# A wavelet and splat convolution kernel: other orders of work on all engines, and one reduction across partitions by TensorE instead of by transfers

## What was changed

The sums of pair 0's moments are formed by two TensorE products with a 0/1 matrix `select`, which GpSimd builds at the start, and VectorE copies them out of PSUM; pair 1 keeps its four transfers. The transfers of the gelu results are issued by SyncE instead of ScalarE. The Haar sums of tile 2 are done by GpSimd, no longer by VectorE. The rest are other positions in the orders of work. Cut to its core:

```diff
+        bank_mom = bank_tr[0][:, 0:PB * MOM]
...
-                      {3: 0, 4: 1, 5: 2, 7: 3, 8: 4}, {}]
-        TURN_WEIGHTS = (2, 10)
-        MERGE_WEIGHTS = (2, 14)
+                      {3: 0, 4: 1, 5: 2, 8: 3, 9: 4}, {}]
+        TURN_WEIGHTS = (2, 11)
+        FIRST_TURNS = 4
+        SUM_MOMENTS = (2, 6)
+        MERGE_WEIGHTS = (2, 17)
...
-        HI_AFTER = {2: [(0, 0)], 3: [(0, 1), (0, 2)], 4: [(0, 3)], 5: [(0, 4)],
+        HI_AFTER = {2: [(0, 0)], 3: [(0, 1)], 5: [(0, 2)], 6: [(0, 3)], 7: [(0, 4)],
...
-        LO_AFTER = {5: [(0, 0), (0, 1), (0, 2)], 6: [(0, 3)], 7: [(0, 4)],
+        LO_AFTER = {5: [(0, 1)], 6: [(0, 2)], 7: [(0, 3)], 8: [(0, 4)],
# SyncE
+            def activations_in(b, pieces=range(4)):
+                n = quarter(b)
+                for g in pieces:
+                    sp.wait_ge(gelu_done, FREE + NC * b + (n * (g + 1) - 1) // CR + 1)
+                    if b >= 2 and g == 0:
+                        sp.wait_ge(k1_done, b - 1)
+                    sp.dma_start(piece(yp[b % 2], b)[g:P:4],
+                                 y[b % 2][:, n * g * PATCH:n * (g + 1) * PATCH]).then_inc(yp_in[b], 16)
...
             subbands(0)
-            moments(0)
             subbands(1)
+            activations_in(0, range(1))
             subbands(2)
-            moments(1)
+            activations_in(0, range(1, 2))
+            moments()
+            activations_in(0, range(2, 3))
             subbands(3)
+            activations_in(0, range(3, 4))
             residual_in(0)
             residual_in(1)
+            activations_in(1)
             low_residual_in()
-            for b in range(B):
+            activations_in(2)
+            for b in range(B - 2):
                 store(b)
-                if b + 2 < B:
-                    residual_in(b + 2)
+                residual_in(b + 2)
+            activations_in(3)
+            store(B - 2)
+            store(B - 1)
# GpSimd
             def sums(t, h0, h1):
-                pool.wait_ge(x1_done, 2 * (t + 1))
+                pool.wait_ge(merged, len(W_BANKS))
+                pool.wait_ge(x1_done, 2 * TILES)
...
+            halves = ident.rearrange("p (b c n) -> p b c n", b=PB, n=2)
+            pool.tensor_tensor(select[:, :, :].rearrange("p b (c g) -> p b c g", g=4),
+                               halves[:, :, :, 0:1].to_broadcast([P, PB, C, 4]),
+                               halves[:, :, :, 1:2].to_broadcast([P, PB, C, 4]), ALU.add).then_inc(select_done, 1)
...
+            sums(2, 0, PATCH)
             sums(3, 0, PATCH)
# ScalarE
             tap0(1)
+            gelu(0, range(1))
             squares(2, 1)
+            gelu(0, range(1, 2))
             squares(3, 0)
-            gelu_back(0, range(1))
             squares(3, 1)
-            gelu_back(0, range(1, 5))
+            gelu(0, range(2, 5))
+            depthwise_hi(1)
             normalise_subbands(2)
-            depthwise_hi(1)
+            gelu(0, range(5, NC))
             tap0(2)
-            gelu_back(0, range(5, NC))
+            gelu(1, range(1))
             normalise_subbands(3)
-            gelu_back(1, range(5))
+            gelu(1, range(1, 5))
             depthwise_hi(2)
+            gelu(1, range(5, NC))
             tap0(3)
-            gelu_back(1, range(5, NC))
-            gelu_back(2, range(5))
+            gelu(2, range(5))
             depthwise_hi(3)
-            gelu_back(2, range(5, NC))
-            gelu_back(3, range(NC))
+            gelu(2, range(5, NC))
+            gelu(3, range(NC))
# TensorE
+            def moments():
+                ...
+                for b in range(PB):
+                    last = pe.matmul(bank_mom[:, MOM * b:MOM * (b + 1)], select[:, b, :], mom[:, 0:MOM],
+                                     start=True, stop=True, skip_group_check=True)
+                last.then_inc(mom_sum, 1)
...
-            for m in range(TB):
+            for m in range(FIRST_TURNS):
                 turn(0, m)
...
+                    if t == 0 and 0 <= n - 2 < TB - FIRST_TURNS:
+                        turn(0, FIRST_TURNS + n - 2)
# VectorE
             residual(1, 0)
+            pixels_lo(2, range(2))
             sums(1, 0)
-            pixels_lo(2)
+            pixels_lo(2, range(2, TB))
...
             sums(1, 1)
+            dve.wait_ge(mom_sum, 1)
+            dve.tensor_copy(rmom, bank_mom).then_inc(mom_read, 1)
             pixels_lo(3, range(1, 3))
+            image_moments(0)
             full_weights()
-            image_moments(0)
             pixels_lo(3, range(3, TB))
             residual(2, 0)
-            depthwise(0, {4: [weights_lo]})
+            depthwise(0, {5: [weights_lo]})
...
             residual(2, 1)
-            sums(2, 0)
             residual(3, 0)
-            sums(2, 1)
             residual(3, 1)
             depthwise(1, {5: [lambda: image_moments(1)]})
...
-            result(0)
             depthwise(3, {})
             last_tap(3)
             depthwise_lo(3)
-            for b in range(1, B):
+            for b in range(B):
                 result(b)
```

More of the change, by code:

```diff
@@ L151, in splat_wavelet_kernel @@
         swap = sb("swap", [P, P])
+        select = sb("select", [P, PB, P])
         def view(names):
@@ L163, in splat_wavelet_kernel @@
          cscale, omax, omx, romx, espl, first_sum, first_negm) = view(
-            [3 * CH, 2 * CH, CH, 72, 4, 16, PAIRS * MOM, B * 2 * MOM, PB * MOM, 12 * PAIRS] + 12 * [1])
+            [3 * CH, 2 * CH, CH, 72, 4, 16, PAIRS * MOM, PB * 2 * MOM, PB * MOM, 12 * PAIRS] + 12 * [1])
         STATS = SP // 6
@@ L255, in splat_wavelet_kernel @@
         mv_done, mv_partner = sem("mv_done"), sem("mv_partner")
-        swap_done = sem("swap_done")
+        swap_done, select_done = sem("swap_done"), sem("select_done")
         first_count, first_step, first_sq = sem("first_count"), sem("first_step"), sem("first_sq")
@@ L266, in splat_wavelet_kernel @@
         ht_in = [sem(f"subbands_in{b}") for b in range(B)]
-        mom_in = [sem(f"mom_in{q}") for q in range(PAIRS)]
+        mom_in, mom_sum, mom_read = sem("mom_in"), sem("mom_sum"), sem("mom_read")
         negm_done = sem("negm_done")
@@ L440, in _ @@
             sp.dma_start(x_sb[:, 1, :], xv[1]).then_inc(x_in[2], 16)
-            def moments(q):
+            def moments():
+                q = 1
                 sp.wait_ge(sq_done, 2 * NG * (q + 1))
@@ L446, in moments @@
                 sp.wait_ge(negm_done, q + 1)
-                for b in range(PB * q, PB * (q + 1)):
+                for b in range(PB):
                     for n in range(2):
@@ L450, in moments @@
                                       half_of(mom, b, n)[:, MOM * q:MOM * (q + 1)].unsqueeze(1).to_broadcast([32, 4, MOM])
-                                      ).then_inc(mom_in[q], 16)
+                                      ).then_inc(mom_in, 16)
             def subbands(t):
@@ L764, in gelu @@
                     ins.then_inc(gelu_done, 1)
[L766 to L778, removed]
             for n in range(CH):
@@ L798, in _ @@
                 pixels_hi(2, m)
-                if m == 1:
+                if m == 2:
                     normalise(1, 1)
@@ L880, in turn @@
                     pe.wait_ge(xh_act, t + 1)
+                if at == (TILES - 1) * TB + 3:
+                    pe.wait_ge(mom_read, 1)
                 if turns_before(at):
@@ L917, in splat, with moments @@
                         last.then_inc(splat_done, 1)
+            def moments():
+                pe.wait_ge(sq_done, 2 * NG)
+                pe.wait_ge(x1_done, 4)
+                pe.wait_ge(negm_done, 1)
+                pe.wait_ge(select_done, 1)
+                pe.wait_ge(xt_lo_done, (TILES - 1) * TB + 1)
+                for b in range(PB):
+                    last = pe.matmul(bank_mom[:, MOM * b:MOM * (b + 1)], select[:, b, :], mom[:, 0:MOM],
+                                     start=True, stop=True, skip_group_check=True)
+                last.then_inc(mom_sum, 1)
             def weights():
@@ L952, in _ @@
                         exchange(1)
+                    if (t, n) == SUM_MOMENTS:
+                        moments()
                     if (t, n) == TURN_WEIGHTS:
@@ L1067, in sums @@
                 link(row_sums(dve, t, h0, h1))
[L1068 to L1071, removed]
                 ins = column_sums(dve, t, h0, h1)
@@ L1122, in image_moments @@
                 var, total, d = (gn2[:, 12 * q + 2 * n:12 * q + 2 * n + 2] for n in (0, 1, 5))
-                dve.wait_ge(mom_in[q], 64)
-                two = gmom[:, 2 * PB * MOM * q:2 * PB * MOM * (q + 1)].rearrange("p (b n m) -> p b n m", b=PB, n=2)
                 both = rmom.rearrange("p (b m) -> p b m", b=PB)
-                link(dve.tensor_tensor(both, two[:, :, 0], two[:, :, 1], ALU.add))
+                if q:
+                    dve.wait_ge(mom_in, 64)
+                    two = gmom.rearrange("p (b n m) -> p b n m", b=PB, n=2)
```

(5 more changed lines are left out.)

## What the kernel has to compute

```python
def _gn(v, G=32, eps=1e-05):                    # v: [4, 32, 96, 96], one group per channel
    g = v.reshape(B_, G, C_ // G, H_, W_)
    ...
x = x + _L0_conv_ref(_gn(x), L0_conv_sigma_x, L0_conv_sigma_y, L0_conv_opacity)
x = x + _L1_conv_ref(_gn(x), L1_conv_dw_w, L1_conv_dw_b, L1_conv_pw_w, L1_conv_pw_b, L1_conv_cv_w, L1_conv_cv_b)
...
# L0: each 48x48 patch is a sum of 2304 Gaussian images, weighted by its pixels
out = jnp.einsum('bpc,phw->bchw', weighted, kt)
out = jnp.clip(out, 0.0, 1.0)
...
# L1: Haar transform (4*32 channels of 48x48), three convolutions, gelu, inverse transform
t = _conv2d(t, dw_w, dw_b, groups=C4, pad=1)
t = _conv2d(t, pw_w, pw_b, groups=1, pad=0)
t = _conv2d(t, cv_w, cv_b, groups=1, pad=1)
t = jax.nn.gelu(t, approximate=False)
```

## Where the time went without the edit

| what | us |
|---|---|
| median of three executions | 251.97 |
| the profiled execution, its time | 249.19 |
| its span in the profile | 247.1 |
| TensorE busy with products | 201.9 (82%) |
| VectorE busy | 207.2 (84%) |
| ScalarE busy | 129.4 (52%) |
| GpSimd busy | 92.6 (37%) |

### One profiled run, no edit

How to read it: one execution, slowest core, us unless ns; L and a number is a source line. 1 busy time by engine, 2 the same in 40 slices (tenths; PEclk the granted TensorE clock), 3 DMA queues, 4 the chain that set the end, 5 groups by cost and what they waited for, 6 DMA issues and landing times.

```text
span 247.1 us, 3696 instructions
## 1 busy us (share of the span) xinstructions
PE 201.9 (82%) x1416; PEld 139.8 (57%) x1416; DVE 207.2 (84%) x262; ACT 129.4 (52%) x266; POOL 92.6 (37%) x69
## 2 busy tenths in 40 slices
PE   0102597899987998599999499879999899999992
PEld 0002476768865886388875266536665566666660
DVE  1798799999798974999999999989979999920825
ACT  2614696560874738741559922884339521833121
POOL 0755679750490025000002924204920393059100
PEclk9999999999997999799999799999999999999997
DMA  6980000000006044000002559969301870165434
GB/s 204 389 348 23 0 0 4 0 3 0 15 0 181 24 89 107 0 3 0 3 1 59 132 120 253 230 172 117 87 26 46 286 182 33 48 263 119 189 146 96
DMA packets 12467, 24.68 MB, mean 100 GB/s; under 512 B 6163, under 2 KB 7205, under 8 KB 11301
## 3 DMA queue, kind: packets, MB, share of 16 engines
q1 hardware_dynamic: 9188, 19.57, 28.8%
q10 hardware_dynamic: 3264, 4.93, 6.2%
HBM read 6.15 MB, written 4.72 MB: 44 GB/s over the span
## 4 chain that ended last, share of the span: by engine, by line
PE 43%; ACT 14%; issue 2%; DVE 1%; ACTq 1%; DVEq 0%
PE bank L972 33%; PE bank L912 8%; ACT bank L737 4%; ACT kt L762 3%; ACT acc L737 1%; PE bank L934 1%; ACT cst L711 1%; DVE x_sb L1189 1%; ACT u_hi L747 1%; ACT xt_u L747 1%; PE bank L939 1%; ACT xh_t L723 1%; ACT L762 1%; ACT r_sb L696 0%; ACTq L777 0%
## 5 line engine op out<-in xcount | busy, mean ns | idle before, releaser
L912 PE MATMUL bank<-kt,xt_u 128*128 128x280 f16 (+14 forms) x648 | 76.5, 278 | 1.3 <-DVE kt L1041 1.3
L912 PEld LDWEIGHTS bank<-kt,xt_u 128*128 128x128 f16 x648 | 60.3, 100 | 14.9 <-POOL kt L554 1.8
L1136 DVE SCALAR_TENSOR_TENSOR bank<-xh_t,dwc,bank 128x2304 f32<-128x2304 f32 (+2 forms) x42 | 65.3, 1592 | 1.8 <-ACT bank L737 1.1
L762 ACT ACTIVATE kt<-bank,cbias,small 128x8 f32<-128x8 f32 (+5 forms) x96 | 33.6, 436 | 50.0 <-PE bank L972 49.3
L972 PE MATMUL bank<-u_hi,cv_t 128*128 128x376 f16 (+2 forms) x216 | 53.6, 329 | 4.8 <-ACT kt L762 4.8
L972 PE MATMUL bank<-xt_u,cv_t 128*128 128x376 f16 (+2 forms) x324 | 52.5, 324 | 2.4 <-ACT kt L762 1.8
L972 PEld LDWEIGHTS bank<-xt_u,cv_t 128*128 128x128 f16 x324 | 31.6, 98 | 23.2 <-issue 3.1
L972 PE MATMUL bank<-kt,cv_t 128*128 128x376 f16 (+2 forms) x108 | 35.6, 330 | 0.0
L972 PEld LDWEIGHTS bank<-u_hi,cv_t 128*128 128x128 f16 x216 | 21.4, 99 | 19.6 <-issue 6.6
L696 ACT ACTIVATE r_sb<-bank,small 128x480 f32<-128x480 f32 (+1 forms) x20 | 12.0, 638 | 24.0 <-PE bank L912 24.0
L1136 DVE SCALAR_TENSOR_TENSOR acc<-xh_t,dwc,acc 128x2304 f32<-128x2304 f32 (+2 forms) x14 | 21.8, 1588 | 2.2 <-ACT acc L737 2.0
(11 more groups left out here) (126 smaller groups left out, 246.6 us busy)
## 6 DMA issues: line engine op xcount, KB each, us to landing
ht<-hp SPq DMA_DIRECT2D x16, 288.0 KB, 5.0
kt<-kt ACTq DMA_DIRECT2D x12, 288.0 KB, 3.9
r_sb<-x_sb SPq DMA_DIRECT2D x3, 1152.0 KB, 10.4
out_dram<-r_sb SPq DMA_DIRECT2D x3, 1152.0 KB, 4.2
x_sb<-in_x_dram SPq DMA_DIRECT2D x2, 1152.0 KB, 8.8
x_sb<-in_x_dram SPq DMA_DIRECT2D x1, 2304.0 KB, 15.3
u_hi<-in_L_conv_cv_w_dram SPq DMA_DIRECT2D x1, 576.0 KB, 11.7
x_sb<-x_sb SPq DMA_DIRECT2D x2, 288.0 KB, 6.7
```

The costliest lines, as they stand in the source:

```text
L762: ins = act.activation(yv[:, h0:h1, c0:c1], ov_[:, h0:h1, c0:c1], ACT.Gelu, bias=cbias[:, 3 * k + m:3 * k + m + 1], scale=cscale)
L912: last = pe.matmul(o[:, lo - r0:hi - r0, c0:c1], xt[:, xs, t % 2, n, :], src[:, lo - ROWS[a][0]:hi - ROWS[a][0], :], start=(first and (xs, ...
L1136: return dve.scalar_tensor_tensor(rows, tap_in(b, t)[:, g0:g1], tap_w(t), rows, ALU.mult, ALU.add)
```

## Expected

TensorE's splats were taken to set the pace up to 127 us, then the last convolution to 240 us; 252.0 - 4.5 + 1 = 248.5, with a little of the gelu waits won 248.0 us, range 243.5 to 252.0.

## On the chip

Change in run time: +2.1%.

The changed kernel takes 254.58 us (median of four executions, 253.2 to 255.47); the kernel before, run beside it, 251.03 us (248.14 to 252.16). The ratio is 1.021 with a 95% interval of 1.011 to 1.032: slower by about 2%. The profiled execution took 254.61 us, its span is 252.8 us.

The account below looks back on a forecast made before the run.

Parts of the forecast that it names:

- The convolution starts 4.5 us earlier: Before the last convolution: shorter TensorE waits for split pixels and copied weights start it about 4.5 us earlier.
- Image 1's moments come too late for VectorE, 4.5 us of wait: In the last convolution: pair 1's moments land 21.4 us after its start, VectorE asks at 16.9 and waits 4.5 us.
- The convolution as a whole becomes no shorter: Last convolution: gains inside it are given back, image 1 starting 32.3 us after its start against 31.8 before.
- The tail loses 1 us: At the end: result(0) comes after the last taps, GpSimd's sums of images 1 and 2 queue behind it, 1 us lost.
- The other side: Tail: gelu transfers in SyncE's order delay residual loads and last inverse sums, 6 us instead of 1, 253 us; slower 0.10.

## Review

### Why the prediction was wrong

The prediction was 248.0 us, a gain of 1.6%, with a range up to 252.0; measured were 254.58 us against 251.03, a loss of 2.1% in the ratio. In the timelines the forecast's parts were 4.5 us won before the last convolution, nothing lost in it and 1 us lost in the tail behind it; they came out as 6.3 won, 5.1 lost and 6.6 lost.

The main cause of the measured loss lies in two places that the new fixed orders made. The larger is the tail: result(0), VectorE's last step for image 0, moved behind image 3's taps, which held GpSimd's sums of image 1 for 21.7 us; image 1's result on VectorE then ran beside GpSimd's sums and took 7.5 us instead of 2.6; and in SyncE's program the gelu transfers of image 3 stood behind a residual transfer that waits for image 1's store. VectorE's last sums began 7.5 us after TensorE's first product for them, instead of 0.8. Putting result(0) back ahead of the taps cut this to 2.5 us and, where the moments had already been moved, the time from 253.3 to 249.15 us; putting the gelu transfers ahead of the residual cut it to 0.8, and the time from 245.71 to 242.41 (1.8 us of this in the profiled spans). The other is image 1 of the convolution, for which TensorE waited 10.1 us and then lost 2.5 us at the lower clock: pair 1's moments, which VectorE works up amid image 1's taps, landed 6.6 us after it asked, and behind that wait lay a second one, GpSimd's Haar sums, which hold VectorE's small operations. With the transfers in time, and then the operations after tap 7, TensorE's wait fell to 8.4 and to 3.75 us, the time by 2.6 us (251.79 to 249.15) and by 3.4 us (249.15 to 245.71, across two chips; 2.5 us by the ratios to the kernel before on each). With all of these orders mended the change is a gain: 242.41 us, 2.4% under the 247.71 and 249.24 us of the kernel before on that chip.

Point by point:

- **The convolution starts 4.5 us earlier.** It started 6.3 us earlier in the profiled execution, and 2.6 to 6.7 us in those of the variants. The two waits of TensorE, 2.7 us for split pixels and 3.5 us before the merge of the weights, were gone, the second wholly, where I had expected 1 us of it to stay. With them went the lower clock behind them, which no term had: 27 splat products that took 4.38 us took 3.16, the six of the merge 2.21 instead of 3.62 (granted clock 0.94 from 101 to 127 us before, 1.00 from 101 to 120 us after). The wait of 2.3 us that the moments' products have for ScalarE's squares was not foreseen.
- **Image 1's moments come too late for VectorE, 4.5 us of wait.** Right in mechanism, too small in size: 6.64 us. I had let VectorE, GpSimd and SyncE all move with TensorE's start. But VectorE came to splitting image 0's result into its two float16 parts only 2.7 us earlier (119.08 instead of 121.77), so its residual sums ended late against the start of the convolution: GpSimd began 5.7 us after that start, the moments landed 25.4 us after it instead of 21.4, and VectorE began image 1's taps 5.5 us after it instead of 3.5. That GpSimd's sums of tile 3 would run beside VectorE's work on the moments I had not seen; with the transfers in time it cost 4.6 us.
- **The convolution as a whole becomes no shorter.** It became longer, from 113.3 to 118.4 us from its first product to the first one of the inverse: the failing step here is that an earlier start is kept. Image 1 began 36.3 us after the convolution's start, not 32.3: 1.9 us for VectorE's later taps and 2.1 us for its longer wait; and the 2.5 us at the lower clock behind TensorE's wait stood in no term. With the splat part of the change alone and the old orders behind it, a start 4.7 us earlier became 1.5 us at the inverse, and 0.5% in time (ratio 0.995, 0.989 to 1.001), since VectorE, which split image 0 only 1.0 us earlier, sets the start of image 1. It has no time to catch up: an image's 14 taps (22.0 us), its split (2.9) and one result (2.6) on VectorE are 27.5 us in the kernel before, where TensorE needs 26.4 us for an image.
- **The tail loses 1 us.** It lost 6.6 us (7.5 instead of 0.8 us between TensorE's first product of the inverse and VectorE's last sums), and this is the step that turned a gain into a loss: up to the inverse the changed kernel was still 1.2 us ahead, at the end of the span 5.7 us behind. I had seen the second sums queue behind result(0), but had let the rest of the chain run at the pace of GpSimd. In fact it went by VectorE's result(1), store of image 1, residual of image 3, gelu transfers of image 3, VectorE's result(3), one after the other, since SyncE issues in program order. That result(1) would meet GpSimd's sums and take 7.46 us instead of 2.62 was in no term either; it did so in both profiles with result(0) behind image 3's taps and in none of those with it ahead.
- **The other side.** I had named a tail that grows by 6 us, with 253 us, because gelu transfers in SyncE's order hold up the residual loads and the last sums. The size is what happened; the holding was the other way round, the store and the residual load held the gelu transfers. A time slower by over 1% had been given a chance of 0.10.

The Trainium skill, "SBUF — State Buffer", section "SBUF: two separate sides", says that VectorE and GpSimd share one pair of ports, which whoever starts first keeps for its whole instruction, and that a VectorE instruction with two inputs in SBUF is subject to that. The trace agrees: the operations with two SBUF inputs ran 1.23, 1.84 and 2.03 us, each to the end of a GpSimd instruction, while a reduction with one input took its 0.17 us, and the taps, with one input in PSUM, kept their pace beside the same sums (13.4 us for the first six of image 1, and 13.5 us for those of image 0 while GpSimd stood idle).

### What to carry to other kernels

When one engine starts earlier, ask of each other engine by how much it moves too: a gain in front of a stage is worth only what the engine that limits the stage gets of it. A queue in program order makes every transfer wait for the slowest condition ahead of it, so transfers that the end depends on go ahead of those that wait for a store. And when a wait is taken away, look for a second holder of the same work behind it before counting the whole wait as gain.

### What the runs showed of the hardware

Operations of 128x2 elements on VectorE, 0.16 us alone, took up to 2.03 us beside GpSimd instructions of 2.1 us. The cost goes by the other engine's instruction, not by the operation's own size, so a chain of small ones is held again and again. Large ones are held too, and hold in turn: two of 128x1152 elements, 2.62 us alone, took 7.46 us beside two GpSimd instructions, one of which took 3.76 us instead of 2.63.

The moments' products come after a wait of 2.1 to 2.8 us for ScalarE. In some executions TensorE's clock stayed at full speed after it, in others it fell: the 24 splat products behind them took 2.62 us in the profile of the changed kernel, after a wait of 2.33 us, 4.28 us with the splat part alone, after 2.18, and 4.95 us with result(0) put back, after 2.77 us (granted clock 0.83 from 80 to 100 us, idle time included). That moves the start of the convolution between 120.1 and 124.2 us for the same program up to there, and is part of why single profiles differ from the medians. After the wait of 3.75 us before image 1 the clock stayed up in one profile (54 products in 8.78 us) and fell in the next (162 products in 28.85 us instead of 26.4). The Trainium skill, "TensorE: Matmul & The Clock Gate", section "What's actually happening", says that the point at which the clock rises again to full speed varies from run to run; the trace agrees, with 4.28, 4.29 and 4.95 us for the same 24 products in profiles in which the clock had fallen.
